# A prologue rebuilt: sums on TensorE, first products in PSUM, and another order of the loads

### What is the reference?

```python
tr = tr / jnp.sqrt(jnp.einsum('bij,bij->bj', tr, tr))[:, None, :]
te = te / jnp.sqrt(jnp.einsum('bij,bij->bj', te, te))[:, None, :]
sim = jnp.einsum('bij,bik->bjk', te, tr)
...
labels_down = _bilinear(train_labels, (wf, hf)).reshape(nmem, nseq, p2)
p = jax.nn.softmax(softmax_temp * sim, axis=3)
pmt_down = jnp.einsum('mnij,mnj->mni', p, labels_down).reshape(nmem, nseq, wf, hf)
pmt = _bilinear(pmt_down, (wl, hl))
mean = jnp.mean(pmt, axis=0, keepdims=True)
std = jnp.std(pmt, axis=0, ddof=1, keepdims=True)
certainty = jnp.exp(ALPHA / (1.0 + std ** 2) - ALPHA)
return certainty * mean + test_scores
```

### Which lines change?

The loads of the test frame and of pairs 0 to 11 are issued ahead of the stores of labels and roots; pairs 12 to 15 are issued behind the spreads of roots 0 to 3 and of two labels, pairs 16 to 19 and the two upsampling tables last. The sums of squares of pairs 0 to 11 are formed by TensorE straight from the squares, both channel halves, without GpSimd's addition. The scaled test frame and the scaled pair 0 are made by VectorE in PSUM banks and not in SBUF, from a copy of pair 0's root in PSUM; the test frame's low part moves from GpSimd to VectorE. Squares and additions of pairs 12 to 15 are interleaved with the rounding and scaling of pairs 0 to 3. The loop is not changed.

```diff
 REST = 2
 SPREAD = 5
 LABELS = 2
+FIRST = 2 * U
+NEAR = 12
 FIN = 5
 STEPS = 3
...
         n_bank = psum[1][:, 2]
         line_bank = psum[1][0:WL, 3, 0:3 * HF].rearrange("p (k x) -> p k x", k=3)
         te_bank = psum[1][:, 3, 0:PIX]
+        te_first, first_pair, first_rk = psum[0][:, 0:2, 0:PIX], psum[0][:, 2:4, 0:PIX], psum[1][:, 0, 0:PIX]
+        n_next = psum[1][:, 1, 0:JP]
         n_sum, n_y, n_z = (n_bank[:, k * P:k * P + JP] for k in range(3))
-        const_in, lab_in, te_in, x_in = sem("const_in"), sem("lab_in"), sem("te_in"), sem("x_in")
+        const_in, tables_in, lab_in, te_in, x_in = sem("const_in"), sem("tables_in"), sem("lab_in"), sem("te_in"), sem("x_in")
         tr_in = [sem(f"tr_in{s}") for s in range(RAW)]
         rk_out, labd_out, te_rkb_in, quot_out, maps_in = (sem(k) for k in ("rk_out", "labd_out", "te_rkb_in", "quot_out", "maps_in"))
         rkb_in = [sem(f"rkb_in{s}") for s in range(RK)]
...
         hot_ready, maxed, lowered = sem("hot_ready"), sem("maxed"), sem("lowered")
         paired, summed_up, lined, evened, mixed, inverted, certified, blended = (
             sem(k) for k in ("paired", "summed_up", "lined", "evened", "mixed", "inverted", "certified", "blended"))
+        laid, first_scaled, carried = sem("laid"), sem("first_scaled"), sem("carried")
         out_done = sem("out_done")
...
             for done, many in ((quot_out, ROUND_DONE), (maps_in, MAPS_DONE), (x_in, 16), (out_done, 16)):
                 sp.sem_inc(done, many)
+            sp.dma_start(te_raw, te_v[0]).then_inc(te_in, 16)
+            load(0, 0, 0)
+            load(1, 1, 0)
             sp.dma_start(tempc[:, :], temp.rearrange("(o t) -> o t", o=1).broadcast_to((P, 1))).then_inc(const_in, 16)
-            sp.dma_start(te_raw, te_v[0]).then_inc(te_in, 16)
-            sp.dma_start(up[:, :, :], c_up.rearrange("p (k y) -> p k y", k=3)).then_inc(const_in, 16)
-            sp.dma_start(ways[:, :, :].rearrange("p k x -> p (k x)"), c_along.broadcast_to((WL, 5 * GX * UPS))).then_inc(const_in, 16)
-            for q in range(U):
-                load(q, q, 0)
             labels_of(lab_first, 0)
-            for q in range(U, RAW - 2):
-                load(q, q, 0)
-            sp.wait_ge(lab_sum, 1)
-            for q in range(RAW - 2, RAW):
+            for q in range(2, NEAR):
                 load(q, q, 0)
             keep_labels(0, 0)
             keep_roots(0, 0, 7)
+            sp.wait_ge(rk_out, 64)
+            spread_test(0)
+            spread(0, 0)
+            spread(1, 0)
             sp.wait_ge(labd_out, 32)
             for q in range(LABELS):
                 spread_labels(q, 0)
-            sp.wait_ge(rk_out, 64)
-            spread_test(0)
-            for q in range(SPREAD):
-                if q >= RK:
-                    sp.wait_ge(mulled, q - RK + 1)
-                spread(q, 0)
+            spread(2, 0)
+            spread(3, 0)
+            for q in range(NEAR, SQUARE):
+                load(q, q, 0)
+            sp.wait_ge(laid, 1)
+            spread(4, 0)
+            for q in range(SQUARE, RAW):
+                load(q, q, 0)
+            sp.dma_start(up[:, :, :], c_up.rearrange("p (k y) -> p k y", k=3)).then_inc(tables_in, 16)
+            sp.dma_start(ways[:, :, :].rearrange("p k x -> p (k x)"), c_along.broadcast_to((WL, 5 * GX * UPS))).then_inc(tables_in, 16)
+            sp.wait_ge(first_scaled, 1)
             keep_roots(1, 1, U)
             with sp.Fori(0, NSEQ // 2) as n2:
...
                 act.wait_ge(evened, n + 1)
                 act.wait_ge(te_rkb_in, n * 16 + 16)
-                act.wait_ge(const_in, 48)
+                act.wait_ge(const_in, 16)
                 act.activation(te_bank, te_rkb[:, :], ACT.Copy, scale=tempc[:, 0:1]).then_inc(te_heated, 1)
             def round_test(n, par):
...
             act.sem_inc(evened, 1)
             act.sem_inc(certified, 1)
             square_test(0)
-            for q in range(SQUARE):
+            for q in range(FIRST):
                 square(q, q, 1)
             heat_test(0)
-            round_test(0, 0)
-            for q in range(ROUND):
-                round_up(q, q)
+            act.wait_ge(rkb_in[0], 16)
+            act.copy(first_rk, rkb[0][:, :]).then_inc(laid, 1)
+            act.wait_ge(te_scaled, CC)
+            act.copy(te_hi[:, 0:CC * PIX].rearrange("p (c k) -> p c k", c=CC), te_first).then_inc(te_rounded, 1)
+            square(FIRST, FIRST, 1)
+            act.wait_ge(first_scaled, 1)
+            act.copy(hi[0], first_pair).then_inc(rounded, 1)
+            square(FIRST + 1, FIRST + 1, 1)
+            round_up(1, 1)
+            for q in range(FIRST + 2, SQUARE):
+                square(q, q, 1)
+            round_up(2, 2)
             def sequences(guarded):
                 with act.Fori(0, NSEQ // 2) as n2:
...
                 if k == 0:
                     pool.wait_ge(evened, n + 2)
+                    pool.wait_ge(tables_in, 32)
                     pool.wait_ge(inverted, n + 1)
                     pool.wait_ge(blended, n * 2 + 2)
                 line, x0 = ((0, 0), (0, 1), (1, 0), (2, 0), (2, 1))[k]
...
             pool.sem_inc(paired, 1)
             pool.sem_inc(mixed, MIX)
             pool.sem_inc(blended, 2)
-            add_test(0)
-            for q in range(SQUARE):
+            pool.sem_inc(mulled, 1)
+            scale(1, 1, 1)
+            pool.wait_ge(added, FIRST)
+            add(FIRST, FIRST)
+            add(FIRST + 1, FIRST + 1)
+            pool.wait_ge(rest, 2)
+            scale(2, 2, 1)
+            for q in range(FIRST + 2, SQUARE):
                 add(q, q)
-            for q in range(TSC):
-                scale(q, q, 1)
-            for c in range(CC):
-                rest_test(0, 0, c)
-            for q in range(TSC, SCALE):
-                scale(q, q, q // RK + 1)
+            scale(3, 3, 1)
             with pool.Fori(0, NSEQ // 2) as n2:
                 for s, par, i, u in slots():
...
                 done = b * RSQ + step
                 bits = root_r[:, :].bitcast(I32)
                 if step == 0:
-                    dve.wait_ge(normed, b + 1)
+                    if isinstance(b, int) and b == 0:
+                        dve.wait_ge(added, U)
+                        dve.wait_ge(te_added, 1)
+                    elif not isinstance(b, int):
+                        dve.wait_ge(normed, b + 1)
                     dve.tensor_scalar(n_y.bitcast(I32), n_sum.bitcast(I32), 1, None, ALU.arith_shift_right).then_inc(root, 1)
                     return
                 dve.wait_ge(root, done)
...
             dve.sem_inc(summed_up, 1)
             dve.sem_inc(inverted, 1)
             dve.sem_inc(summed, SUMMED0)
-            dve.wait_ge(const_in, 48)
+            dve.wait_ge(const_in, 16)
             dve.tensor_scalar(hot[:, :], tempc[0:1, :], tempc[0:1, 0:1], LIMIT * LIMIT, ALU.mult, ALU.is_gt).then_inc(hot_ready, 1)
             add_labels(lab_first, 0)
             for step in range(RSQ):
                 inverse_root(0, step)
+            dve.wait_ge(te_heated, 1)
             for c in range(CC):
-                scale_test(0, c)
-            for q in range(REST):
-                take_rest(q, q)
+                dve.tensor_tensor(te_first[:, c, :], te_raw[:, c, :], te_bank, ALU.mult).then_inc(te_scaled, 1)
+            dve.wait_ge(laid, 1)
+            dve.tensor_tensor(first_pair, raw[0], first_rk.rearrange("p (o k) -> p o k", o=1).broadcast_to((P, CC, PIX)),
+                              ALU.mult).then_inc(first_scaled, 1)
+            dve.wait_ge(added, FIRST)
+            dve.tensor_copy(n_sum, n_next).then_inc(carried, 1)
+            dve.wait_ge(te_rounded, 1)
+            te_at = slice(0, CC * PIX)
+            dve.tensor_tensor(te_lo[:, te_at].rearrange("p (c k) -> p c k", c=CC), te_first,
+                              te_hi[:, te_at].bitcast(F32).rearrange("p (c k) -> p c k", c=CC), ALU.subtract).then_inc(te_ready, CC)
+            dve.wait_ge(rounded, 1)
+            dve.tensor_tensor(lo[0], first_pair, hi[0].bitcast(F32), ALU.subtract).then_inc(rest, 1)
+            take_rest(1, 1)
+            dve.wait_ge(carried, 1)
             for step in range(RSQ):
                 inverse_root(1, step)
             dve.wait_ge(inited, 13)
...
                 pe.wait_ge(added, b * U + U)
                 if test is not None:
                     pe.wait_ge(te_added, test + 1)
-                if not (isinstance(b, int) and b == 0):
-                    pe.wait_ge(root, b * RSQ)
+                pe.wait_ge(root, b * RSQ)
                 rows = U if test is None else U + 1
                 for r in range(rows):
                     for g in range(4):
...
                                        te_ss[:, at] if r == U else sumsq[:, (s + r) % SUM, at],
                                        start=(r == 0), stop=(r == rows - 1))
                 mm.then_inc(normed, 1)
+            def row(of, to, r, first):
+                for c in range(CC):
```

(17 more changed lines are left out.)

### Where does the old version spend its time?

How to read it: one execution, slowest core, us unless ns; L and a number is a source line. 1 busy time by engine, 2 the same in 40 slices (tenths; PEclk the granted TensorE clock), 3 DMA queues, 4 the chain that set the end, 5 groups by cost and what they waited for, 6 DMA issues and landing times.

```text
span 2746.1 us, 59786 instructions
## 1 busy us (share of the span) xinstructions
PE 2673.6 (97%) x15694; PEld 2204.8 (80%) x15694; DVE 2130.8 (78%) x5412; ACT 2114.9 (77%) x4905; POOL 1894.6 (69%) x1252
## 2 busy tenths in 40 slices
PE   2999999999999999999999999999999999999996
PEld 2888888888888888888888888888888888888885
DVE  3777787878877788777777878787778877887785
ACT  4777777777777777777777777777777777777775
POOL 6676766767667676776767667676676767667675
PEclk9999999999999999999999999999999999999998
DMA  7766667676666766667666766666667676676764
GB/s 237 194 190 189 179 190 204 184 197 182 187 184 184 193 194 195 194 188 198 190 192 175 196 196 188 193 184 184 184 182 203 193 192 190 181 210 187 192 175 129
DMA packets 246165, 520.35 MB, mean 189 GB/s; under 512 B 40872, under 2 KB 175888, under 8 KB 245753
## 3 DMA queue, kind: packets, MB, share of 16 engines
q1 hardware_dynamic: 245753, 515.80, 67.5%
HBM read 512.18 MB, written 3.52 MB: 188 GB/s over the span
## 4 chain that ended last, share of the span: by engine, by line
PE 97%; DMA 1%; issue 1%; POOL 1%; SPq 0%; DVE 0%; POOLq 0%; ACT 0%; DVEq 0%; ACTq 0%
PE banks L753 92%; PE banks L736 4%; DMA labd<-lab_down 1%; DMA raw_all<-L_conv_train_labels 0%; PE banks L765 0%; POOL tsc_all L482 0%; DMA rkb<-rkd 0%; SPq L224 0%; POOL te_lo L493 0%; POOL prods L499 0%; POOL terms L512 0%; DVE lo_all L612 0%; SPq L233 0%; DVE gram L665 0%; DVE lab_rows L625 0%
## 5 line engine op out<-in xcount | busy, mean ns | idle before, releaser
L636 DVE CUSTOM_DVE_ANT_0 banks<-banks,labb 121x484 f32<-121x484 f32 x1920 | 1269.7, 668 | 547.8 <-ACT banks L389 542.0
L389 ACT ACTIVATE banks<-banks 121x484 f32<-121x484 f32 x1920 | 1077.9, 561 | 579.0 <-PE banks L753 576.3
L753 PE MATMUL banks<-hi_all,te_hi 128*121 128x484 f32 x3840 | 1472.3, 383 | 23.7 <-POOL te_lo L493 23.6
L753 PE MATMUL banks<-lo_all,te_hi 128*121 128x484 f32 x3840 | 1465.9, 382 | 0.0
L476 POOL TENSOR_TENSOR sumsq<-sq_all 128x484 f32<-128x484 f32 x496 | 611.6, 1233 | 813.5 <-DVE lo_all L612 796.1
L753 PE MATMUL banks<-hi_all,te_lo 128*121 128x484 f32 x3840 | 1154.6, 382 | 0.0
L482 POOL TENSOR_TENSOR tsc_all<-raw_all,rkb 128x968 f32<-128x968 f32 x484 | 1106.8, 2287 | 10.5 <-DMA rkb<-rkd 10.5
L753 PEld LDWEIGHTS banks<-hi_all,te_hi 128*121 128x121 f32 x3840 | 700.3, 182 | 177.7 <-issue 37.9
L753 PEld LDWEIGHTS banks<-hi_all,te_lo 128*121 128x121 f32 x3840 | 699.8, 182 | 143.1
L753 PEld LDWEIGHTS banks<-lo_all,te_hi 128*121 128x121 f32 x3840 | 699.8, 182 | 140.3
L612 DVE TENSOR_TENSOR lo_all<-tsc_all,hi_all 128x968 fp32r<-128x968 f32 x482 | 630.9, 1309 | 2.1 <-ACT hi_all L377 2.0
(11 more groups left out here) (54 smaller groups left out, 482.2 us busy)
## 6 DMA issues: line engine op xcount, KB each, us to landing
raw_all<-L_conv_train_feats SPq DMA_DIRECT2D x500, 484.0 KB, 7.2
rkb<-rkd SPq DMA_DIRECT2D x485, 242.0 KB, 6.9
labb<-labd SPq DMA_DIRECT2D x482, 228.8 KB
te_both<-L_conv_test_feat SPq DMA_DIRECT2D x17, 484.0 KB, 8.3
te_both<-L_conv_train_labels SPq DMA_DIRECT2D x32, 226.9 KB, 3.7
rkd<-rk_rows SPq DMA_DIRECT2D x260, 2.8 KB
te_rkb<-rkd SPq DMA_DIRECT2D x17, 242.0 KB, 5.7
one<-quotd SPq DMA_DIRECT2D x68, 58.6 KB
```

The costliest lines, as they stand in the source:

```text
L389: act.activation(bank, bank, ACT.Exp, accum_out=column(den, par, s, t)).then_inc(exped, 1)
L636: dve.tensor_tensor_reduce(out=s_bank[(s * JT + t) % BANKS], in0=s_bank[(s * JT + t) % BANKS], in1=labb[s % LAB][:, :], scale=1.0, scalar=0.0,
L753: mm = pe.matmul(s_bank[(s * JT + t) % BANKS], te_part(te, par, c, t), part[:, c, :], start=(k == 0), stop=(k == 5))
```

### What were the times without the change?

| | before |
|---|---|
| time, median of 3 | 2748.98 us |
| profiled execution, its own time | 2748.28 us |
| its span | 2746.1 us |
| TensorE matmul busy | 2673.6 us (97%) |
| VectorE busy | 2130.8 us (78%) |
| ScalarE busy | 2114.9 us (77%) |
| GpSimd busy | 1894.6 us (69%) |
| DMA, mean | 189 GB/s |

### Faster or slower?

The kernel needs nearly the same time, 0.42% less.

| | before | after |
|---|---|---|
| time, median | 2749.12 us (5 runs) | 2737.92 us (5 runs, 2737.22 to 2738.59) |
| ratio, with its 95% interval | | 0.9958 [0.9947, 0.9969] |
| span of the profiled execution | 2746.1 us | 2735.4 us |
| first score matmul | 53.95 us | 38.48 us |
| from there to the end of the span | 2692.2 us | 2696.9 us |

The kernel is 11.2 us faster. The score matmuls start 15.47 us earlier, and what follows takes 4.8 us longer (2696.9 - 2692.2 = 4.7 from the rounded rows), though the loop does the same sums and products.

What follows compares the result with a forecast made beforehand. The prediction took TensorE's score matmuls to bound the kernel after the start, so only an earlier start, 53.95 to about 38.5 us, would count: 2748.98 - 15.5 = 2733.5 us, range 2729.5 to 2740; chance of faster 0.93.

Steps and rivals of the forecast that it cites:

- The start: Ahead of the loop: the first score matmul was put near 38.5 us, 15.5 us earlier than before.
- pair 12 arrive: Loads ahead of the loop: pair 12, loading behind seven spreads, was put at 35.5 us; ScalarE squares it before rounding pair 0.
- its square, the rounding and the subtraction of pair 0: Last steps before the first score matmul: 1.0, 1.0 and 1.3 us, giving a start near 38.5 us.
- Pair 5 was squared: Prologue: still at about 16.9 us, since labels and pairs move in nearly the same order.
- the roots ended: Prologue: near 21.8 us instead of 25.03, with TensorE's rows in place of GpSimd's additions.
- the roots' store landed: Store ahead of the loop: near 25.5 us, behind twelve pairs and not twenty, the queue being empty near 23.5 us.
- pair 0's root was there: Spread of the roots: near 30 us, a spread taking 4 to 5 us with the test's row first.
- the first product ended: Prologue: ScalarE's two copies and VectorE's products were to end near 33 us.
- No stall in the first pairs: Loop's start: GpSimd and ScalarE some us behind, nearly all hidden by six banks of slack; nothing taken off.
- the change leaves that loop alone: Score matmul loop, 92% of the chain: untouched, so the 15.5 us earlier start should reach the end almost whole.
- The strongest rival in the prediction: Loop: late GpSimd and queue stall each of 480 pairs by 0.05 us, 24 us in all, giving 2757; chance of slower 0.02.
- the forecast's upper bound of 2740 us: Top of the forecast range for the whole kernel: late loads stall the first pairs.

### Why was the prediction right on the start and wrong on the end?

The kernel got faster because its score matmuls, which bound it from their start on, start 15.47 us earlier (38.48 us and not 53.95); it got only 11.2 us faster because the added TensorE instructions ahead of the loop moved the loop's code, and TensorE now pauses behind each of the seven jumps back to its start, 4.23 us in all.

- **The start.** Forecast 38.5 us, measured 38.48; that it agrees so closely is partly luck. The forecast let pair 12 arrive at 35.5 us and put 1.0, 1.0 and 1.3 us behind it for its square, the rounding and the subtraction of pair 0, which add up to 38.8 and not to 38.5; pair 12 came 0.64 us sooner than that, and what followed took 3.62 us and not 3.3. Pair 5 was squared at 16.91 us (forecast 16.9) and the roots ended at 21.59 us (21.8). Between them three terms were too large: the roots' store landed at 24.22 us (25.5), pair 0's root was there at 28.34 us (30), the first product ended at 30.40 us (33). None of that counted, because ScalarE squares pair 12 before it rounds pair 0, and pair 12 came at 34.86 us (35.5). That this wait sets the start is shown twice: ScalarE is idle for 4.54 us on that load, and with all twenty pairs loaded ahead of the stores the chain from the store's landing to the start took 9.75 us in place of 14.26.
- **What made the start earlier.** Both the order of the loads and the new sums and products do. With a like order of the loads alone, sixteen pairs in front, in the kernel before, the score matmuls started 8.83 us earlier and the kernel took 2740.94 us; so the new sums and products, with twelve pairs in front and not sixteen, are worth the other 6.64 us of the 15.47. With all twenty pairs again in front of the stores in the changed kernel, they started 10.75 us earlier and it took 2743.15 us; so the loads of pairs 12 to 19 behind the stores are worth 4.72 us. That kernel keeps the rest of the new order (test frame and labels early, the test's root first, the tables last), so no run shows what the new sums and products give under the old order, and 8.83 and 10.75 are not two parts of a sum. The late pair 12 alone holds the changed kernel's start up by some 4.5 us.
- **No stall in the first pairs.** GpSimd and ScalarE began the loop some us behind, and the forecast took nothing off. From pair 1 to pair 58 the lead went from 15.10 to 15.20 us, so that held. The first pair lost 0.37 us: some matmuls at its start begin 0.40 us apart and not 0.22, and eight of these gaps are so wide where the kernel before has six. That is the lower of TensorE's two clocks, and no late transfer: in three other kernels (16 or 52 small matmuls more, or the order of the loads alone) the rows show a granted clock of 0.50 for the stretch with this spacing, and 1.00 behind it. For the changed kernel and the one before the rows show 1.00 there, though the spacing is the same; for these two the lower clock is read from the spacing alone.
- **The step that failed:** "the change leaves that loop alone", and so a shift of the start should reach the end almost whole. The loop's sums and products were left alone, their place in TensorE's code was not. The change adds about 208 instructions (52 more matmuls in the source, each two weight loads and two matmuls in the trace) ahead of the loop. Instructions come in pieces of 16.4 KB. By our reading, the piece that holds the loop's start now ends some 30 instructions behind it (some 26 TensorE records lie between the jump and the pause), TensorE has used it up 2.2 us behind the first matmul, and the next piece has come too late: its fetch lands at 1.69 us behind the first jump, and the matmul behind the pause begins 1.23 us after that. The trace shows no ends of pieces, so this reading rests on the times of the fetches and on the runs with moved code. The strongest rival in the prediction, a stall of 0.05 us in every pair from late transfers, is not there at all: between the jumps the lead moves by no more than 0.10 us. That the time came out below the forecast's upper bound of 2740 us is luck as to the cause: that bound was meant for late loads in the first pairs.
- **The loop is not quite unchanged, and that is not the cause.** A wait for the two upsampling tables moved into it, two instructions more on TensorE in each pass of some 4,230. The kernel before with the new order of the loads alone has the same two, and its seven jumps cost 0.70 us, with 143 fetches as before.
- **Shown by moving the code alone.** With 16 more small matmuls ahead of the changed kernel's loop, 64 instructions, TensorE's waits for which the profile shows no cause went, the fetches fell from 151 to 144, the seven jumps cost 0.23 us, and the kernel took 2734.29 us, 0.8 us from the forecast of 2733.5. With 52 small matmuls ahead of the loop in the kernel before, and nothing else changed, seven pauses of the same kind appeared, and the kernel took 2753.62 us against 2749.76. So neither the order of the loads nor the new sums are at fault, and nor is the clock, which is granted at 1.00 from the second pair to the last in all these kernels. The transfers were in fact slack there: in the 3.7 us behind the first jump the DMA engines were busy 8% of the time, with a pause of 0.5 us.

The Trainium skill, "Runtime: NRT & Kernel Launch", section "Instruction fetch mechanics", says that an engine's instructions are refilled in blocks of 16 KiB, 256 instructions, that prefetch is purely sequential, and that a taken branch to a target outside the current window of two pages forces a fetch and stalls the engine. The traces agree on the size of a fetch (16.4 KB). A stall at a jump fits them too: the matmuls on either side of a jump begin up to 0.47 us apart before and 0.64 us after, against the usual 0.22, though no run isolates the cause of that. The larger pause here does not stand at the jump itself but 2.2 us behind the first matmul, by our reading at the end of the piece jumped into. The same section calls the cost of crossing a boundary "mostly hidden". That fits the kernel before, whose score matmuls show no wait between 300 and 2600 us, and does not fit the changed one, where a boundary seems to follow so closely on a jump.

### What carries over to other kernels?

When TensorE binds a kernel through a long loop, the gain of a shorter prologue is its earlier start, less what the loop loses, and the loop's unchanged source does not settle that: compare the two traces' matmuls one by one around each jump back, and count the fetches on the instruction queue. Some more instructions ahead of the loop can give or take a pause at every jump back: here 208 gave it, 0.6 us each, and 64 more took it away. And look for the operation that stands ahead of the critical one in the same engine's program: here a square of pair 12 held up the rounding of pair 0 by 4.5 us.

### What did the runs show of the hardware that was not expected?

- The place of a loop in TensorE's code costs time at each jump back: 0.16 to 1.00 us where, by our reading, a fetched piece ends some 30 instructions behind the loop's start (mean 4.23 / 7 = 0.60 us), and on average 0.03 us (0.23 / 7) with 64 instructions more ahead of the loop and 0.10 us (0.70 / 7) with the old sums and the new order of the loads. These are differences to the kernel before, and single jumps without the pause scatter by up to some 0.4 us either way.
- TensorE went on 1.19 to 1.54 us after such a fetch had landed, at all 21 paused jumps of three kernels (the changed one, the one with all twenty pairs in front, and the kernel before with 52 small matmuls more).
- A small store in DRAM lands at about the time of the loads in front of it: the roots' store took 1.62 us behind twelve pairs, of which ten had landed when it was issued, 3.28 us behind sixteen and 10.30 us behind twenty.
- VectorE's subtraction for the test frame's low part, both halves of the channels in one operation with an operand in PSUM, took 1.16 us, where GpSimd took 3.29 us for the two from SBUF.
